# Decoding index matrices at two pieces in three units instead of three in four, in a kernel of cross-attention and a table-decoded FFN

## The chip, the cores and the metric

One core of one Trainium2 chip. The time is that of the device, in microseconds (us), the median of the runs of one kernel. The engines are TensorE (PE, with its weight loads as PEld), VectorE (DVE), ScalarE (ACT), GpSimd (POOL) and SyncE (SP), which issues most DMAs; each runs its own instructions in order and waits for the others by semaphores.

## The reference

A block with two residual steps on x, 1024 rows (4 x 256) of 256:

```python
q = layernorm(x) @ Wq + bq                      # 16 heads of 16
k, v = split(ctx @ Wkv + bkv)                   # 1024 keys
q, k = round to 8 bits per row and head; v = round to 8 bits per column
attn = softmax(q k^T / 4); attn = round to 255 steps of its largest, per row
x = x + tanh(g_xattn) * ((attn @ v) @ Wp + bp)
gate, up, down = lut[gate_idx], lut[up_idx], lut[down_idx]   # 16 values, 688 x 256 indices each
h = layernorm(x)
x = x + tanh(g_ffn) * ((silu(h @ gate^T) * (h @ up^T)) @ down^T)
```

The three weight matrices of the FFN are not given as numbers but as indices into a table of 16 values, and the kernel has to decode them.

## The kernel before

**Units.** The 1024 queries are 8 tiles of 128 rows (NT); a tile has 16 heads (H). A unit u is one head of one tile, u = 16 t + h, 128 units in all. For each unit PE makes the scores of 128 queries and 1024 keys (`scores`, L1004, two products side by side), DVE takes their minimum with a sign change into a bias (`max_unit`, L818), ACT makes the exponentials as 16-bit integers (`exp_unit`, L632), for each two units SP issues one DMA that transposes them (`transpose_probs`, L339), and six units later PE multiplies by v (`times_v`, L1030, LAG = 6). The scores lie in buffers S of PSUM.

**Buffers.** Up to unit TRIPLE there are two score buffers, S[0] and S[1], since S[2] takes the decoded pieces; from TRIPLE on there are three, and scores run two units ahead instead of one. TRIPLE is set by the unit of the last piece: 44 before. The exponentials have three pair buffers up to the same unit and six after it, so at first the exponentials of a pair need the transpose of the pair three earlier to have landed.

**Decode.** The indices of a matrix are loaded as 32-bit integers into the place of the later weights (`idx_sb`), cast to 16 bits on ACT (`indices_to_16_bits`, at the units in TO_16_BITS), written to DRAM (`keep_indices`, KEEPS), and read back so that each row comes to eight partitions (`spread_indices`, SPREADS, two chunks a matrix in the tiles and three DMAs a chunk). The work is then cut into 30 pieces (NP): nine of the gate matrix, nine of the up matrix, twelve of the down matrix. Piece i has a unit, PIECE_AT[i]. In this unit DVE compares the indices with each partition's own number (`mark_places`, L809, two instructions), in the next PE multiplies the marks by the table's values (`decode_weights`, L1093), and in the one after ACT copies the result from PSUM (`store_parts`) and POOL adds its three parts into the weights (`add_parts`).

**Order.** There is no planner: each engine's function calls `beside(u)` once in each unit, and tables of units and heads (slots) say what is done there. What stands in one unit of one engine is queued behind all that stands in earlier ones. SP's queue, too, is written out by hand: for each unit the transpose of a pair, the keep, the spread, the transpose of the next queries, and the store of a finished tile.

**FFN.** Tile p's gate and up products run in tile p + 2 (GU, heads 2 to 9, into bank B), its down products at heads 14 and 15 of the same tile (DOWN, `down`, also into B), DVE's `result` in head RES of the tile after, and SP's store one head later. The first of the next tile's gate products waits for that result, as they share the bank. Before the first tile's gate products all gate and up pieces must be stored, before its down products all 30 pieces.

**Clearing.** The last rows of the padded weights are set to zero on POOL (`clear_weights`), after the cast of all three index matrices and before the first piece is added.

Of the kernel before, what the change touches and what calls it, by code (L numbers as in the profile page):

```python
# [6 lines left out]
def gated_cross_attention_and_lut_ffn(  # L7
# [27 lines left out]
    H = 16  # L35
# [30 lines left out]
    SPREADS = {5: (1, 0), 11: (1, 1), 17: (2, 0), 24: (2, 1)}  # L66

    PIECE_AT = {1 + 4 * i // 3: i for i in range(NP)}
# [12 lines left out]
    with ExitStack() as ctx:  # L81
# [143 lines left out]
        RES, STORE = 1, 2  # L225
# [5 lines left out]
        DOWN = {14: (0, FCH // 2), 15: (FCH // 2, FCH)}  # L231
        IDLE = (0, 4, 10)
        LATE_PV = (2, 6, 8, 13)

# [6 lines left out]
        TO_16_BITS = {0: 1, 2: 2}  # L241
# [47 lines left out]
        KEEPS = {1: 1, 4: 2}  # L289
# [14 lines left out]
        def _(sp):  # L304
# [49 lines left out]

            def spread_indices(m, c):
                sp.wait_ge(kept[m], 16)
                if m >= 2:
                    sp.wait_ge(s["hot_ready"], len([q for q in PIECES if q[0] <= m - 2]))
                cols = slice(CHUNKS[m][c], CHUNKS[m][c + 1])
                for rows, groups, first in SPREAD_PARTS:  # L360
                    n = rows.stop - rows.start
                    sp.dma_start(spread[m % 2][first:first + 4 * n, cols], idx_dram[m, rows, cols].unsqueeze(1).broadcast_to(
                        [n, VG // 2, cols.stop - cols.start])).then_inc(in_spread[m][c], 16)
# [10 lines left out]
            for m in range(1, MATS):  # L374
                sp.dma_start(idx_sb[m], idx[m, :, :]).then_inc(in_idx[m], 16)
# [4 lines left out]
            for u in range(NU):  # L380
# [3 lines left out]
                elif u % 2:  # L384
                    transpose_probs(u // 2)
                if u in KEEPS:
# [6 lines left out]
                if t >= 3 and h == STORE:  # L393
# [6 lines left out]
        def _(pool):  # L400
# [68 lines left out]
            def add_parts(i):  # L469
                m, at, n, rows = PIECES[i]  # L470
                pool.wait_ge(s["parts_stored"], i + 1)
                if i == 0:
                    pool.wait_ge(s["cleared"], 3)
# [38 lines left out]
            def beside(u):  # L512
                t, h = divmod(u, H)
                if u - 2 in PIECE_AT:
                    add_parts(PIECE_AT[u - 2])
                if h == XBIAS:
# [12 lines left out]
            def clear_weights():  # L529
                pool.wait_ge(s["idx16_ready"], MATS)  # L530
                pool.memset(wd[:, FCH - 1, :], 0.0).then_inc(s["cleared"], 1)
                pool.memset(wg[:, :, F:], 0.0).then_inc(s["cleared"], 1)
                pool.memset(wu[:, :, F:], 0.0).then_inc(s["cleared"], 1)
# [20 lines left out]
            clear_weights()  # L554
# [151 lines left out]
        def _(dve):  # L706
# [165 lines left out]
            def beside(u):  # L872
                t, h = divmod(u, H)
                if t >= 3 and h == RES:
# [52 lines left out]
        def _(pe):  # L927
# [169 lines left out]
            def beside(u):  # L1097
# [25 lines left out]
                if t >= 2 and h in DOWN:  # L1123
                    if DOWN[h][0] == 0:
                        pe.wait_ge(s["x1_ready"], t)
                        if t == 2:
                            pe.wait_ge(s["weights_stored"], NP)
                    down(t - 2, range(*DOWN[h]))
                if u - 1 in PIECE_AT:
# [96 lines left out]
```

## Time and profile before

| | |
|---|---|
| time, median of 3 runs | 299.13 us (298.56 to 299.19) |
| profiled execution, its own time | 301.16 us |
| its span, first to last instruction | 299.4 us |
| PE busy | 243.3 us, 81% |
| DVE busy | 241.8 us, 81% |
| ACT busy | 206.5 us, 69% |
| POOL busy | 154.7 us, 52% |
| DMA queue of SP and ACT, share of 16 engines | 93.1% |
| mean granted clock of PE | 0.852 |
| DVE, 128 minima L818 | 153.0 us, 1219 ns each |
| ACT, 128 exponentials L632 | 95.7 + 46.5 us |
| DVE, 60 marking instructions L809 | 34.2 us |

The page cuts the span into 40 slices of 7.5 us and gives each engine's busy share in each as a digit in tenths. PE's granted clock is at its upper level in the first four slices, near half in most of the next thirteen, and at its upper level from the 18th slice on. The tables of groups give for each line of the kernel the busy time, the mean of one instruction, and the idle time of the engine ahead of it with what ended that. DMA share is the mean over 16 DMA engines of the time that their packets took, which can exceed one where packets overlap.

### The profile page before, as it was taken

The numbers are of one execution on the slowest core, as the hardware profiler recorded it, in microseconds if no ns is written. First come the engines' busy times: TensorE is split into PE (matmuls) and PEld (weight loads), VectorE is DVE, ScalarE is ACT, GpSimd is POOL, SyncE is SP. The second block draws the span as 40 slices with busy tenths as digits, with TensorE's granted clock in tenths as the row PEclk, the third lists the DMA queues.
The fourth block names the chain that finished last, engine by engine and source line by source line (L and its number), as shares of the span: only waits on it lengthen the run. The fifth ranks groups of instructions, "written<-read, shape, count | busy, mean of one in ns | idle before, by whom it ended". The sixth has DMA issues, their size and how long they took to land. (4 is left out here: it accounts for less than half of the span.)

```text
span 299.4 us, 7199 instructions
## 1 busy us (share of the span) xinstructions
PE 243.3 (81%) x2672; PEld 170.1 (57%) x2672; DVE 241.8 (81%) x501; ACT 206.5 (69%) x386; POOL 154.7 (52%) x287
## 2 busy tenths in 40 slices
PE   6996068773947577997999999899999989998986
PEld 5752033542524344675567657666667656677874
DVE  4798997993698868998899899899899899873232
ACT  0534088592648574868979979979988988966222
POOL 1576454761286234976676457447447533533320
PEclk9999555557566557599999999999999999999799
DMA  7659999999999999999689999999997999997001
GB/s 260 200 177 191 216 315 222 231 219 195 255 157 244 200 230 207 190 136 190 118 181 228 200 204 195 205 207 212 217 222 164 178 242 192 191 198 155 8 0 36
DMA packets 166710, 56.79 MB, mean 190 GB/s; under 512 B 161554, under 2 KB 164756, under 8 KB 166036
## 3 DMA queue, kind: packets, MB, share of 16 engines
q1 hardware_dynamic: 164096, 54.24, 93.1%
q10 hardware_dynamic: 2580, 2.10, 2.1%
q8 instruction: 21, 0.34, 0.4%
q14 instruction: 13, 0.11, 0.1%
HBM read 13.85 MB, written 2.11 MB: 53 GB/s over the span
## 5 line engine op out<-in xcount | busy, mean ns | idle before, releaser
L818 DVE TENSOR_SCALAR_CACHE_REDUCE ctxT_sb<-S 128x1024 f16<-128x1024 f32 x128 | 153.0, 1219 | 25.1 <-PE S L1004 24.4
L632 ACT ACTIVATE work<-S,ebias 128x1024 uint16<-128x1024 f32 x86 | 95.7, 1114 | 38.9 <-DVE ctxT_sb L818 20.5
L1004 PE MATMUL S<-keysT,qT 64*128 64x512 f16 x256 | 56.4, 439 | 24.2 <-ACT work L632 14.0
L632 ACT ACTIVATE spread<-S,ebias 128x1024 uint16<-128x1024 f32 x42 | 46.5, 1111 | 3.7 <-DVE ctxT_sb L818 3.6
L1004 PEld LDWEIGHTS S<-keysT,qT 64*128 64x128 f16 x256 | 12.5, 95 | 44.0 <-ACT work L632 20.4
L506 POOL TENSOR_TENSOR vT<-vT 128x256 f32<-128x256 f32 x21 | 15.3, 729 | 41.5 <-ACT vT L666 41.5
L482 POOL TENSOR_TENSOR parts<-parts 128x160 f32<-128x160 f32 (+3 forms) x30 | 16.5, 551 | 38.6 <-ACT parts L641 38.6
L809 DVE TENSOR_SCALAR marks<-spread,group_sb 128x1280 bf16<-128x1280 bf16 (+3 forms) x60 | 34.2, 612 | 2.0 <-PE S L1093 1.1
L1062 PE MATMUL B<-yT,wg 128*128 128x128 f32 x144 | 25.8, 302 | 1.2 <-ACT vT L666 0.6
L1093 PE MATMUL S<-pickers,marks 128*128 128x48 bf16 (+1 forms) x536 | 24.7, 207 | 0.0
L1093 PEld LDWEIGHTS S<-pickers,marks 128*128 128x128 bf16 (+1 forms) x536 | 22.2, 113 | 3.6 <-issue 3.1
L1062 PEld LDWEIGHTS B<-yT,wg 128*128 128x128 f32 x144 | 19.2, 194 | 6.0 <-ACT yT L654 2.4
L1062 PE MATMUL B<-yT,wu 128*128 128x128 f32 x144 | 22.4, 279 | 0.0
L1030 PE MATMUL A<-vint,work 128*128 128x16 f16 x240 | 10.7, 172 | 13.5 <-DMA work<-work 9.1
L1030 PEld LDWEIGHTS A<-vint,work 128*128 128x128 f16 x240 | 8.3, 99 | 20.7 <-issue 10.7
L1062 PEld LDWEIGHTS B<-yT,wu 128*128 128x128 f32 x144 | 19.4, 196 | 0.0
L1074 PE MATMUL B<-wd,vT 128*128 128x256 f32 x72 | 18.5, 393 | 0.0
L493 POOL TENSOR_SCALAR nt<-rs,half 128x1 f32<-128x1 f32 x21 | 7.6, 363 | 19.8 <-DVE rs L847 18.4
L1030 PEld LDWEIGHTS A<-vint,spread 128*128 128x128 f16 x336 | 11.8, 96 | 9.4 <-issue 7.8
L632 ACT ACTIVATION_READ_ACCUMULATOR work<-S,ebias 128x1 f32 x86 | 17.1, 199 | 0.0
L510 POOL TENSOR_TENSOR vT<-vT 128x256 f32<-128x256 f32 x21 | 15.4, 732 | 1.7
L1030 PE MATMUL A<-vint,spread 128*128 128x16 f16 x336 | 14.8, 170 | 1.6 <-DMA spread<-spread 0.8
(157 smaller groups left out, 455.0 us busy)
## 6 DMA issues: line engine op xcount, KB each, us to landing
spread<-idx_dram SPq DMA_DIRECT2D x2, 688.0 KB
spread<-idx_dram SPq DMA_DIRECT2D x4, 344.0 KB
idx_dram<-idx SPq DMA_DIRECT2D x3, 344.0 KB, 4.5
ctxT_sb<-ctxT SPq DMA_DIRECT2D x2, 512.0 KB, 3.8
out<-x_sb SPq DMA_DIRECT2D x8, 128.0 KB, 2.3
spread<-idx_dram SPq DMA_DIRECT2D x3, 320.0 KB
x_sb<-x ACTq DMA_DIRECT2D x1, 896.0 KB, 13.1
spread<-idx_dram SPq DMA_DIRECT2D x1, 736.0 KB
```

Of the source, the lines that this page charges most:

```text
L482: pool.tensor_tensor(part(0), part(0), part(1), ALU.add).then_inc(s["sum_step"], 1)
L493: pool.tensor_scalar(nt1[:, :], a[:, :], a[:, 0:1], half2[:, 0:1], ALU.mult, ALU.mult).then_inc(s["newton_step"], 1)
L506: pool.tensor_tensor(gu[:, 1, :], gu[:, 0, :], gu[:, 1, :], ALU.mult).then_inc(s["gated_ready"], 1)
L510: pool.tensor_tensor(h, h, gu[:, 1, :], ALU.mult).then_inc(s["h_ready"], 1)
L632: nc.scalar.activation(probs[pair_buffer(p)][:, j, :], score_buffer(u)[:, :], ACT.Exp, bias=ebias[u % 3][:, :], scale=-1.0, accum_out=psum ...
L809: last = nc.vector.tensor_scalar(target, source, group_sb[:, v:v + 1], None, ALU.is_equal)
L818: nc.vector.tensor_scalar(junk[:, u % 2, :], score_buffer(u)[:, :], math.log(PMAX), None, ALU.add, ALU.min, accum_out=ebias[u % 3][:, :]). ...
L1004: last = nc.tensor.matmul(score_buffer(u)[:, c * HALF:(c + 1) * HALF], qT[t % 2][c * R:(c + 1) * R, h, :], keysT[c * R:(c + 1) * R, h, :], ...
L1030: last = nc.tensor.matmul(O[:, h * D:(h + 1) * D], probsT[pair_buffer(p)][:, j, i, :].bitcast(fp16), vint[:, i, h * D:(h + 1) * D], start= ...
L1062: last = nc.tensor.matmul(bank[:, half + j * P:half + (j + 1) * P], w[:, k, c * P:(c + 1) * P], yT[:, k, :], start=(k == 0), stop=(k == CC ...
L1074: last = nc.tensor.matmul(down_bank(p), h[:, c * P:(c + 1) * P], wd[:, c, :], start=(c == 0), stop=(c == FCH - 1))
L1093: last = nc.tensor.matmul(target, hot[i % HOTS][v][:, first:first + rows], pickers[:, v, :, :], start=(v == 0), stop=(v == VP - 1))
```

## The change

The decode is spread over 45 units instead of 40. PIECE_AT gives two pieces in three units; the last piece has unit 44 instead of 39, so TRIPLE is 50 instead of 44. The spreads stand at units 7, 14, 21 and 29 instead of 5, 11, 17 and 24. The third index matrix (down) is loaded at unit 9 instead of before the first unit, cast at unit 13 instead of 2, and kept at unit 16 instead of 4. The clearing of the down matrix's last rows is taken out of the others' and stands at unit 16; the first piece waits for the other two only. The down products of tile 0 stand at units 48 and 49 (heads 0 and 1 of the fourth tile) instead of 46 and 47, and the result and the store of tile 0 one head later.

```diff
-    SPREADS = {5: (1, 0), 11: (1, 1), 17: (2, 0), 24: (2, 1)}
+    SPREADS = {7: (1, 0), 14: (1, 1), 21: (2, 0), 29: (2, 1)}
-    PIECE_AT = {1 + 4 * i // 3: i for i in range(NP)}
+    PIECE_AT = {1 + 3 * i // 2: i for i in range(NP)}
...
-        RES, STORE = 1, 2
...
+        FIRST_DOWN = {3 * H: DOWN[14], 3 * H + 1: DOWN[15]}
...
+        def result_slot(t):
+            return 1 if t > 3 else 2
...
-        TO_16_BITS = {0: 1, 2: 2}
+        TO_16_BITS = {0: 1, 13: 2}
...
-        KEEPS = {1: 1, 4: 2}
+        LOADS, KEEPS = {9: 2}, {1: 1, 16: 2}
...
-            for m in range(1, MATS):
-                sp.dma_start(idx_sb[m], idx[m, :, :]).then_inc(in_idx[m], 16)
+            load_indices(1)
...
+                if u in LOADS:
+                    load_indices(LOADS[u])
...
-                if t >= 3 and h == STORE:
+                if t >= 3 and h == result_slot(t) + 1:
                     store(t - 3)
...
                 if i == 0:
+                    pool.wait_ge(s["cleared"], 2)
+                if m == 2:
                     pool.wait_ge(s["cleared"], 3)
...
+                if u - 3 in TO_16_BITS and TO_16_BITS[u - 3] == 2:
+                    clear_down()
...
-            def clear_weights():
+            def clear_gate_and_up():
+                pool.wait_ge(s["idx16_ready"], 2)
+                pool.memset(wg[:, :, F:], 0.0).then_inc(s["cleared"], 1)
+                pool.memset(wu[:, :, F:], 0.0).then_inc(s["cleared"], 1)
+
+            def clear_down():
                 pool.wait_ge(s["idx16_ready"], MATS)
                 pool.memset(wd[:, FCH - 1, :], 0.0).then_inc(s["cleared"], 1)
-                pool.memset(wg[:, :, F:], 0.0).then_inc(s["cleared"], 1)
-                pool.memset(wu[:, :, F:], 0.0).then_inc(s["cleared"], 1)
...
-                if t >= 3 and h == RES:
+                if t >= 3 and h == result_slot(t):
                     result(t - 3)
...
-                if t >= 2 and h in DOWN:
+                if t >= 3 and h in DOWN:
                     if DOWN[h][0] == 0:
                         pe.wait_ge(s["x1_ready"], t)
-                        if t == 2:
-                            pe.wait_ge(s["weights_stored"], NP)
                     down(t - 2, range(*DOWN[h]))
+                if u in FIRST_DOWN:
+                    if FIRST_DOWN[u][0] == 0:
+                        pe.wait_ge(s["x1_ready"], 2)
+                        pe.wait_ge(s["weights_stored"], NP)
+                    down(0, range(*FIRST_DOWN[u]))
```

## Rows read from the trace of the kernel before

**Rows 1.** Stretches: us, busy per engine (instructions), PE's granted clock, DMA share, GB/s.

```profile
38.00:130.30 92.30, 64.12 (x831) 41.58 (x830) 76.22 (x144) 61.51 (x115) 48.85 (x86) 0.58 1.11 218
130.30:146.80 16.50, 14.11 (x217) 10.51 (x215) 13.98 (x28) 13.34 (x27) 11.70 (x22) 1.00 1.00 161
146.80:153.80 7.00, 6.39 (x59) 4.05 (x58) 6.79 (x19) 5.53 (x11) 3.22 (x9) 1.00 0.75 154
153.80:157.70 3.90, 3.80 (x41) 2.38 (x41) 3.90 (x10) 3.73 (x7) 3.55 (x6) 1.00 0.63 143
157.70:267.30 109.60, 103.86 (x1176) 72.66 (x1176) 99.75 (x202) 100.79 (x192) 58.61 (x102) 1.00 1.09 204
```

**Rows 2.** Waits of all engines: waiter, releaser, us in total, times, longest.

```profile
ACT work L632 <- DMA work<-work: 15.1, 5, 5.8
```

**Rows 3.** SP's timeline, 30 to 150 us: start, us, line, DMA it issues.

```profile
35.72 0.44 SPq L375 DMA_DIRECT2D wd<-idx  x1
...
38.70 6.45 SPq L324 DMA_TRANSPOSE vint<-vTint  x2
45.20 2.02 SPq L362 DMA_DIRECT2D spread<-idx_dram  x3
47.27 5.39 SPq L339 DMA_TRANSPOSE work<-work  x1
...
56.35 0.57 SPq L352 DMA_DIRECT2D idx_dram<-idx  x1
...
60.86 2.05 SPq L362 DMA_DIRECT2D spread<-idx_dram  x3
63.03 6.39 SPq L339 DMA_TRANSPOSE work<-work  x1
...
72.60 1.78 SPq L331 DMA_TRANSPOSE qT<-qparts  x1
...
106.09 2.35 SPq L339 DMA_TRANSPOSE zq_both<-work  x1
108.53 2.67 SPq L362 DMA_DIRECT2D spread<-idx_dram  x3
111.31 5.76 SPq L339 DMA_TRANSPOSE work<-work  x1
...
119.48 2.04 SPq L339 DMA_TRANSPOSE zq_both<-work  x1
121.64 3.66 SPq L339 DMA_TRANSPOSE work<-work  x1
```

**Rows 4.** Timeline: exponentials of units 12, 28, 30 and 36, idle before in brackets.

```profile
73.04 1.11 ACT L632 ACTIVATE work<-S,ebias 128x1024 uint16<-128x1024 f32 x1 [5.78 <-DMA work<-work]
...
111.61 1.11 ACT L632 ACTIVATE work<-S,ebias 128x1024 uint16<-128x1024 f32 x1 [0.36 <-DVE ctxT_sb L818]
...
119.27 1.11 ACT L632 ACTIVATE work<-S,ebias 128x1024 uint16<-128x1024 f32 x1 [2.65 <-DMA work<-work]
...
131.59 1.11 ACT L632 ACTIVATE work<-S,ebias 128x1024 uint16<-128x1024 f32 x1 [1.39 <-DVE ctxT_sb L818]
```

**Rows 5.** DMA issues: out<-in, KB, us from issue to landing.

```profile
wd<-idx SPq DMA_DIRECT2D x1, 688.0 KB, 6.2
```

**Rows 6.** Marking instructions (busy us, mean ns, idle before); minimum of unit 42.

```profile
L809 DVE TENSOR_SCALAR marks<-spread,group_sb 128x1024 bf16<-128x1024 bf16 x20 | 10.3, 558 | 0.6 <-PE S L1093 0.5
...
142.88 1.23 DVE L818 TENSOR_SCALAR_CACHE_REDUCE ctxT_sb<-S 128x1024 f16<-128x1024 f32 x1 [2.11 <-PE S L1004]
```

**Rows 7.** Timeline: second half of tile 0's down products; result of tile 0.

```profile
152.88 1.54 PE L1074 MATMUL B<-wd,vT 128*128 128x256 f32 x6
...
155.00 0.48 DVE L870 SCALAR_TENSOR_TENSOR x_sb<-B,tg2h,x_sb 128x256 f32<-128x256 f32 x1
```

**Rows 8.** Timeline: scores of units 28 and 50, two products each.

```profile
109.44 0.61 PE L1004 MATMUL S<-keysT,qT 64*128 64x512 f16 x2 [0.26 <-ACT work L632]
...
154.36 0.39 PE L1004 MATMUL S<-keysT,qT 64*128 64x512 f16 x2
```

More of the change, by code:

```diff
@@ L353, in keep_indices, with load_indices @@
                              idx16[:, m, :]).then_inc(kept[m], 16)
+            def load_indices(m):
+                sp.dma_start(idx_sb[m], idx[m, :, :]).then_inc(in_idx[m], 16)
             def spread_indices(m, c):
@@ L553, in _ @@
                 pool.tensor_scalar(wp_sb[:, k, :], wp_sb[:, k, :], vscale[:, k:k + 1], UNIT, ALU.mult, ALU.mult).then_inc(s["wp_scaled"], 1)
-            clear_weights()
+            clear_gate_and_up()
             pool.wait_ge(s["bp_scaled"], 1)
```

## The prediction

> **What bounds the kernel now.** I read the page first (busy shares, the row of the granted clock), then the table of stretches, the waits, SP's own timeline, and last the timeline around single units. A unit is one head of one query tile: scores on PE, a minimum on DVE (L818), an exponential on ACT (L632), and for each two units a transpose by DMA. DVE does 128 such minima and 60 marking instructions for the decode; no other engine has more to do on each unit, so I keep the account on DVE. Its work is the same before and after; what the change can move is DVE's idle time.
>
> The stretches [rows 1] start and end where the minima of units 36, 45, 49 and 52 start. From 38.0 to 130.3 us DVE works 76.22 of 92.30, so 16.1 idle; from unit 36 to 45 it is idle 2.5 of 16.5, from 45 to 49 0.2 of 7.0, from 49 to 52 nothing. Later, to 267.3, it is idle 9.9 of 109.6 and PE 5.7. So the first 36 units are where time lies.
>
> What ends the waits there is the transposes: ACT waits 15.1 us in five times for the landing of one buffer [rows 2]. The exponentials of units 12 and 30 are two of these: 12 starts at 73.04 after 5.78 idle, 30 at 119.27 [rows 4]. SP's timeline says why [rows 3]. From 45.20 to 121.64 its instructions follow each other with gaps of at most 0.11: SP never waits for work. A spread takes 2.02 to 2.67 to be issued, and the transpose behind it 5.39 to 6.39 in the rows shown, together some 8.2. Five such pairs are 41 of the 76.4 us; two transposes of queries (1.78) and two keeps (0.57) leave 31 for ten other transposes, 3.1 each with their gaps, the quickest shown 2.04. So a spread costs the queue 8.2 - 3.1 = 5.1 us, wherever it stands. Up to unit 33 the queue is the bound; after that DVE, ACT and PE are near it together.
>
> **The change, term by term.** All sums are made on the profiled execution: 301.16 us, 1.76 of it outside its span of 299.4. The median of the runs shown is 299.13, 0.7% less; I add the same difference to it.
>
> *A. Units 0 to 36: -4.0.* The index matrix that no longer is loaded before the first unit takes 0.44 of issue at 35.72 [rows 3] and at most its 6.2 us to landing [rows 5]; what lies behind it (the transposes of v, 6.45 long, and the spread at 45.20) comes earlier by an amount between 0.4 and 6.2. I take 2.1, nearer to the lower end, since the 6.2 hold the time in which a second load of the same size is in flight. The same load comes back at unit 9, behind a transpose, and costs the queue the same. The two cancel for all that stands behind unit 9. The keep of matrix 2 moves from unit 4 to 16, the same issue again; its cast on ACT from unit 2 to 13. There the cast waits for the load, and the exponential of unit 14 stands behind it; but this one waits for the transpose issued just ahead of the load anyway, so it loses some 2 or 3 us that the wait of unit 20, behind the next blocked transpose, takes up (ACT is busy 61.51 of 92.3 [rows 1]). SP's keep waits for the cast three units on, with all transposes behind it; by then it is done. The clearing of wd on POOL waits for it too and stands at unit 16, twelve units before the first piece of matrix 2; POOL's free time covers it (48.85 of 92.3 busy [rows 1]), and uncovered it would hold up add_parts, and with it ACT's store two pieces on, by its own length. The first store of decoded weights loses its wait for that clearing, which DVE doesn't see.
>
> Now the spreads. Before, three of the tile spreads stand ahead of the transpose of pair 11, whose issue ends at 106.09 + 2.35 = 108.44. After, at units 7, 14 and 21, three stand ahead of it too, with the same transposes: again 108.4. But now it is the one right behind a spread, and such a one lands late: the transpose issued at 63.03 ends its issue at 69.42, and the exponential that waited for it starts at 73.04, 3.6 later; the one at 111.31 ends at 117.07 and lets unit 30 go at 119.27, 2.2 later. So pair 11 lands at 111 (2.2 to 3.6 after 108.4), and unit 28, which needs its buffer, starts its exponential at 111.1 where it started at 111.61 [rows 4]. From there to unit 36 it took 131.59 - 111.61 = 20.0. In that stretch after has one full piece and half of another less to mark (1.15 each: two instructions of 558 ns [rows 6] plus the gap), and no wait for a spread's transpose (1.4 of the 2.65 in front of unit 30; the rest is the minimum's). 20.0 - 1.7 - 1.4 = 16.9, so unit 36 at about 128.0. Counted by the queue: pair 15 is now behind the last spread, its issue ends near 124, it lands 2.2 to 3.6 later, at 126 to 127.6. I take 127.6: 4.0 early. Bounds: 1, if the last landing takes the 3.6 of unit 12 and the marks behind it add theirs; 7.5, if the transposes between two spreads go half of the way to the 2.04 of the row at 119.48.
>
> *B. Units 36 to 45: +1.7.* Six pieces are left at unit 36 instead of three, 3 x 1.15 = 3.45 more of DVE. Some of it falls into idle time: units 40 to 43 have two score buffers and no pieces now, and DVE idles 2.11 ahead of one minimum there [rows 6]. Of the 2.5 idle I let 1.7 be filled. Bounds 0.9 (all filled) and 3.45 (none).
>
> *C. Units 45 to 49: +0.9.* The third score buffer comes at unit 50 instead of 44. With two, a unit's scores wait for the exponential two before it; 2.5 idle in nine units [rows 1] is what that costs where it shows, and these units have PE's down products taken out. Bounds 0 and 2.
>
> *D. Units 49 to 52: +3.0.* Here the down products of tile 0 arrive: two halves of 1.54 each [rows 7], at units 48 and 49 instead of 46 and 47. Where they were, PE had room and DVE was full (6.79 of 7.0), so taking them away returns nothing. Where they go, PE is busy 3.80 of 3.90 [rows 1]: 3.1 - 0.1 = 3.0. Behind the second half in PE's queue are the transposes of y and the first gate product of tile 1, which also waits for the result of tile 0; that result (0.48, DVE, [rows 7]) moves to unit 50, where DVE has to wait for PE, and ACT's store of y waits for PE's transposes ahead of the exponential of unit 50. All three wait for the same PE work, so it is paid once. Bounds 0.5, if PE can take it early, and 4, if DVE's and ACT's waits add up.
>
> *E. After unit 52: -0.3.* The rest of the tile runs with 9% of DVE idle, and a little of the delay is made good; 0 to -1.
>
> Sum: -4.0 + 1.7 + 0.9 + 3.0 - 0.3 = +1.3, so 302.5 for the profiled execution and 300.4 for the median. Its own range, with terms that miss independently, is 299.5 to 302. The stretch from 157.7 on is as long as before: it has three score buffers in both.
>
> **The rivals.** *The queue runs empty.* Spreads 7 units apart instead of 6 give the transposes one unit more to catch up. Eight without a spread ahead stand before the one for unit 28; if they go half of the way from 3.1 to the 2.04 of 119.48, that landing comes 8 x 0.5 = 4 us sooner and the units go on at the same pace behind it: A is -7.5 instead of -4.0, the sum -2.2 and the time 296.9. For it: DVE's 16.1 idle is there to be had. Against it: no gap in SP's queue for 76 us, and the change takes nothing out of it. It decides at unit 28: an exponential before 108 there. The Trainium skill (DMA: Bandwidth & Descriptors, section Latency and other measured facts) has 261 GB/s for a DMA transpose with a non-contiguous middle dimension; by it the 524 KB of a pair would take an estimated 2.0 us, which the row at 119.48 reaches and the others don't.
>
> *The down products are hidden.* If D costs its lower bound of 0.5, the sum is -1.2, the time 297.9. For it: PE's ends are modelled, and a busy PE may have room. Against it: the same products at units 46 and 47 needed the third buffer to run ahead.
>
> *The clock rises sooner.* Up to 130.3 PE has 0.58 of its clock, after that 1.00 [rows 1]: a pair of score products takes 0.61 at 1.2 GHz and 0.39 at 2.4 [rows 8]. The rise came when PE's long waits for the queue were over. If they are over from unit 20 on, 16 units have 0.22 less on the way from exponential to minimum, at most 3.5: 296.9 to 300.4, around 298.7. The Trainium skill (TensorE: Matmul & The Clock Gate, section HAM oscillation — how this bites in real kernels) has it as a rule that waits for DMA between bursts of products throw the clock back, so fewer waits would give it back; the thinner decode, with less for PE in each unit, speaks against it here.
>
> *It only moves work.* The stalls stay as long, and what units 0 to 36 gain is paid by the three pieces, the products being hidden in part: 299.1.
>
> *The marks wait for their spread.* A spread is sent 7, 6, 7 and 8 units ahead of its first mark instead of 8, 7, 8 and 9. If two come late by 1.3 with the rest as forecast: 303.
>
> **How the numbers follow.** Forecast 0.42, empty queue 0.24, hidden products 0.10, clock 0.08, work only moved 0.11, late spreads 0.05. What a measurement can tell here is about 0.2%, 0.6 us. Slower by more: 0.37 of the forecast, the late spreads and a little of the moved work, 0.45. Within: most of the moved work, 0.05 of the forecast and part of the clock, 0.17. Faster: 0.38. The range of 296.0 to 302.6 reaches across the empty queue, and leaves out its far end and the late spreads.
>
> **What would show it.** A: SP's queue without gaps up to about unit 31, exponentials of units 28 and 36 near 111 and 127.6; a gap in SP's queue before unit 28 shows the rival. B and C: the minimum of unit 49 near 152.4. D: 6.8 instead of 3.9 us from unit 49 to 52, with DVE's result of tile 0 waiting for PE; under 4.5 and the products are hidden. The granted clock: a rise before 120 shows the third rival. From unit 52 to the end the time must be as before; if it isn't, this account misses a stage.

## The result, and the profile after

The changed kernel takes 305.2 us (median of four runs, 303.6 to 308.39) against 299.16 (298.56 to 300.72) for the kernel before measured beside it: 1.0176 times as long, 95% interval 1.0114 to 1.0238. This ratio and those below are taken over the fast runs alone (here without 308.39), so they can differ from the quotient of two medians. The forecast was 300.4 with a range of 296.0 to 302.6, so the sign was right, and the size and the range were wrong. The profiled execution of the changed kernel took 305.42 us, its span is 303.7 and its mean granted clock 0.826 (0.852 before).

The account is best kept by the starts of DVE's minima, one in each unit, read off DVE's timeline of both traces:

| us | before | after | difference | forecast |
|---|---|---|---|---|
| start to unit 0 | 38.02 | 38.95 | +0.93 | 0 |
| units 0 to 14 | 39.06 | 33.44 | -5.62 | |
| 14 to 28 | 33.27 | 33.50 | +0.23 | |
| 28 to 36 | 19.98 | 23.82 | +3.84 | |
| *0 to 36 (A)* | 92.31 | 90.76 | -1.55 | -4.0 |
| *36 to 45 (B)* | 16.44 | 21.34 | +4.90 | +1.7 |
| *45 to 49 (C)* | 7.08 | 7.06 | -0.02 | +0.9 |
| *49 to 52 (D)* | 3.82 | 7.21 | +3.39 | +3.0 |
| 52 to 127 | 112.53 | 111.81 | -0.72 | -0.3 |
| 127 to the end | 29.21 | 26.52 | -2.69 | 0 |
| span | 299.4 | 303.7 | +4.3 | +1.3 |

The table of stretches of the changed kernel, cut at the same units as [rows 1] (us, busy time of PE, PEld, DVE, ACT and POOL with instructions, granted clock, DMA share, GB/s):

```profile
38.95:129.70 90.75, 62.87 (x770) 38.93 (x771) 74.47 (x140) 60.68 (x111) 45.16 (x80) 0.52 1.07 210
129.70:151.05 21.35, 19.13 (x269) 14.91 (x270) 16.55 (x32) 15.15 (x32) 13.56 (x25) 0.82 0.93 168
151.05:158.10 7.05, 4.38 (x62) 2.57 (x62) 6.84 (x18) 5.39 (x11) 4.60 (x11) 0.98 0.73 139
158.10:165.30 7.20, 7.06 (x48) 5.14 (x45) 3.99 (x8) 3.65 (x7) 6.28 (x12) 0.78 0.82 135
165.30:274.90 109.60, 104.58 (x1193) 73.42 (x1192) 100.14 (x207) 100.83 (x192) 57.26 (x100) 1.00 1.08 203
```

Before, DVE worked 13.98 of the 16.5 us from unit 36 to 45, at full clock. Now it works 16.55 of 21.35 and is idle 4.8, while the clock is 0.82. From unit 49 to 52 PE is as full as before (7.06 of 7.20), for nearly twice the time.

*The queue.* SP's timeline of the changed kernel, start, duration, line and the DMA it issues, answering [rows 3]:

```profile
69.49 0.58 SPq L361 DMA_DIRECT2D wd<-idx  x1
70.11 4.60 SPq L336 DMA_TRANSPOSE qT<-qparts  x1
...
94.95 3.70 SPq L336 DMA_TRANSPOSE qT<-qparts  x1
98.74 2.31 SPq L344 DMA_TRANSPOSE ctxT_sb<-work  x1
101.14 2.06 SPq L370 DMA_DIRECT2D spread<-idx_dram  x3
103.30 6.71 SPq L344 DMA_TRANSPOSE zq_both<-work  x1
110.12 2.91 SPq L344 DMA_TRANSPOSE work<-work  x1
113.12 2.39 SPq L344 DMA_TRANSPOSE ctxT_sb<-work  x1
118.24 1.93 SPq L344 DMA_TRANSPOSE zq_both<-work  x1
120.26 2.41 SPq L370 DMA_DIRECT2D spread<-idx_dram  x3
122.78 6.99 SPq L344 DMA_TRANSPOSE work<-work  x1
129.88 2.18 SPq L344 DMA_TRANSPOSE ctxT_sb<-work  x1
```

The transpose of pair 11 (103.30) stands behind a spread, as forecast. The transpose of queries behind the moved load takes 4.60 where the one of [rows 3] took 1.78. A gap stands at 115.51, and the transpose of pair 15 stands right behind the last spread and takes 6.99. ACT's timeline, exponentials of units 12, 28 and 36, answering [rows 4]:

```profile
67.74 1.11 ACT L648 ACTIVATE work<-S,ebias 128x1024 uint16<-128x1024 f32 x1 [0.36 <-DVE ctxT_sb L834]
...
113.66 1.11 ACT L648 ACTIVATE work<-S,ebias 128x1024 uint16<-128x1024 f32 x1 [6.00 <-DMA zq_both<-work]
...
131.94 1.11 ACT L648 ACTIVATE work<-S,ebias 128x1024 uint16<-128x1024 f32 x1 [2.04 <-DMA work<-work]
```

The wait of unit 12 is gone (5.78 before), one of 6.00 stands at unit 28 instead, and unit 36, which waited for DVE before, waits for the last of those transposes.

*The clock.* The table of stretches again, with the cuts where the granted clock changes its level:

```profile
123.70:130.50 6.80, 6.23 (x59) 4.47 (x60) 6.61 (x12) 5.04 (x11) 6.18 (x12) 0.50 1.10 190
130.50:140.70 10.20, 8.27 (x137) 6.28 (x136) 9.06 (x19) 7.05 (x14) 7.86 (x14) 1.00 1.17 199
140.70:147.60 6.90, 6.61 (x63) 5.32 (x64) 3.24 (x7) 5.24 (x12) 3.52 (x8) 0.51 0.92 178
147.60:157.80 10.20, 7.54 (x121) 4.87 (x117) 9.99 (x25) 8.05 (x16) 5.79 (x13) 1.00 0.53 101
157.80:161.20 3.40, 3.40 (x20) 2.59 (x19) 1.54 (x4) 2.35 (x4) 2.90 (x7) 0.50 1.08 152
```

Twice PE works at 2.4 GHz with room to spare (8.27 of 10.20, 7.54 of 10.20), then falls to 1.2 GHz just as it is needed. From 140.70 to 147.60 it is PE that is full, 6.61 of 6.90, and DVE works 3.24. PE's timeline there:

```profile
140.79 1.22 PE L1078 MATMUL B<-yT,wg 128*128 128x128 f32 x4 [0.46 <-ACT vT L682]
141.81 1.06 PE L1078 MATMUL B<-yT,wu 128*128 128x128 f32 x4
...
144.13 1.20 PE L1078 MATMUL B<-yT,wg 128*128 128x128 f32 x4
145.13 1.06 PE L1078 MATMUL B<-yT,wu 128*128 128x128 f32 x4
145.98 0.85 PE L1109 MATMUL S<-pickers,marks 128*128 128x48 bf16 x16
146.76 0.61 PE L1020 MATMUL S<-keysT,qT 64*128 64x512 f16 x2
```

The scores of unit 43 (146.76) stand behind a gate product of tile 0, an up product and the decode of a piece, the first two at 1.20 and 1.06 where e1's timeline has 0.71 and 0.61 at 2.4 GHz, and DVE's minimum of that unit starts at 147.41 after 2.17 of idle. Before, the decode was over by then.

*The down products*, from PE, DVE and ACT in the timeline, answering [rows 7]:

```profile
158.13 2.91 PE L1090 MATMUL B<-wd,vT 128*128 128x256 f32 x6
...
162.20 1.54 PE L1090 MATMUL B<-wd,vT 128*128 128x256 f32 x6
163.78 0.48 DVE L886 SCALAR_TENSOR_TENSOR x_sb<-B,tg2h,x_sb 128x256 f32<-128x256 f32 x1 [0.67 <-PE B L1090]
164.00 0.37 ACT L670 COPY yT<-A 128x256 f32<-128x256 f32 x1 [3.42 <-PE A L1052]
```

The first half falls into the third low spell. *The end*: the stretch from the start of unit 127's minimum, first of the kernel before, then of the changed one.

```profile
270.20:299.40 29.20, 23.59 (x205) 20.79 (x203) 9.21 (x29) 9.62 (x21) 6.98 (x11) 0.94 0.23 50
```

```profile
277.10:303.70 26.60, 21.79 (x205) 19.34 (x204) 9.22 (x29) 9.63 (x21) 6.98 (x11) 1.00 0.22 55
```

The same instructions, 0.94 against 1.00 of the clock: the execution that the forecast was made on had a low spell in its tail.

### The profile page after: what moved, and what is told of

Read it like the earlier page. It is cut to its first block and busy times, and to the rows that moved or that the text cites. A ratio compares the mean times of both kernels' runs of the same rounds, so it can differ in the third digit from the quotient of the medians.

```text
span 303.7 us, 7210 instructions
## 1 busy us (share of the span) xinstructions
PE 248.9 (82%) x2672; PEld 173.0 (57%) x2672; DVE 242.5 (80%) x501; ACT 207.0 (68%) x386; POOL 154.5 (51%) x287
## 5 line engine op out<-in xcount | busy, mean ns | idle before, releaser
L1020 PE MATMUL S<-keysT,qT 64*128 64x512 f16 x256 | 57.9, 451 | 26.8 <-ACT work L648 17.6
L493 POOL TENSOR_TENSOR parts<-parts 128x160 f32<-128x160 f32 (+3 forms) x30 | 15.8, 527 | 50.6 <-ACT parts L657 50.6
L825 DVE TENSOR_SCALAR marks<-spread,group_sb 128x1280 bf16<-128x1280 bf16 (+3 forms) x60 | 35.5, 632 | 3.0 <-DMA spread<-idx_dram 3.0
L1078 PE MATMUL B<-yT,wg 128*128 128x128 f32 x144 | 27.1, 314 | 1.3 <-ACT vT L682 0.6
L1078 PEld LDWEIGHTS B<-yT,wg 128*128 128x128 f32 x144 | 20.3, 204 | 6.1 <-ACT yT L670 2.6
L1078 PE MATMUL B<-yT,wu 128*128 128x128 f32 x144 | 23.3, 287 | 0.0
L1078 PEld LDWEIGHTS B<-yT,wu 128*128 128x128 f32 x144 | 20.3, 204 | 0.0
L1090 PE MATMUL B<-wd,vT 128*128 128x256 f32 x72 | 19.9, 415 | 0.0
```

The source lines that it names most:

```text
L493: pool.tensor_tensor(part(0), part(0), part(1), ALU.add).then_inc(s["sum_step"], 1)
L825: last = nc.vector.tensor_scalar(target, source, group_sb[:, v:v + 1], None, ALU.is_equal)
L1020: last = nc.tensor.matmul(score_buffer(u)[:, c * HALF:(c + 1) * HALF], qT[t % 2][c * R:(c + 1) * R, h, :], keysT[c * R:(c + 1) * R, h, :], ...
L1078: last = nc.tensor.matmul(bank[:, half + j * P:half + (j + 1) * P], w[:, k, c * P:(c + 1) * P], yT[:, k, :], start=(k == 0), stop=(k == CC ...
L1090: last = nc.tensor.matmul(down_bank(p), h[:, c * P:(c + 1) * P], wd[:, c, :], start=(c == 0), stop=(c == FCH - 1))
```

## The experiments

Theory before them: the loss is three things. The spreads come later and stall unit 28; the late decode leaves PE less to do and then too much, at a low clock; the down products stand on a full PE. Rivals are in each expectation. Of each edit the lines that matter are shown; three dots stand for the rest. The stages of all traces, as in the table above (us), with the ratio to the kernel before and its 95% interval:

| | 0-14 | 14-28 | 28-36 | 36-45 | 45-49 | 49-52 | 52-127 | end | ratio |
|---|---|---|---|---|---|---|---|---|---|
| before | 39.06 | 33.27 | 19.98 | 16.44 | 7.08 | 3.82 | 112.53 | 29.21 | 1 |
| after | 33.44 | 33.50 | 23.82 | 21.34 | 7.06 | 7.21 | 111.81 | 26.52 | 1.0176 |
| e1 | 39.15 | 33.50 | 20.00 | 16.37 | 7.08 | 6.86 | 113.11 | 27.63 | 1.0144 (1.0099-1.019) |
| e2 | 37.45 | 32.05 | 19.81 | 17.52 | 7.62 | 3.83 | 112.40 | 26.45 | 1.0002 (0.9967-1.0037) |
| e3 | 35.94 | 35.59 | 20.78 | 16.43 | 7.08 | 3.82 | 112.28 | 27.39 | 0.9964 (0.9927-1.0001) |
| e4 | 33.11 | 39.57 | 18.64 | 20.83 | 7.16 | 8.39 | 112.41 | 26.34 | 1.014 (1.0095-1.0185) |
| e5 | 33.45 | 33.34 | 22.77 | 19.12 | 11.72 | 3.83 | 112.09 | 26.51 | 1.0214 (1.0158-1.0271) |
| e6 | 32.93 | 34.03 | 24.01 | 23.34 | 7.64 | 5.66 | 112.48 | 27.92 | 1.04 (1.0348-1.0452) |
| e7 | 39.33 | 32.37 | 19.36 | 23.12 | 7.19 | 7.81 | 112.14 | 26.56 | 1.0204 (1.0149-1.0259) |
| e8 | 39.11 | 32.89 | 20.04 | 16.37 | 7.08 | 6.42 | 114.30 | 29.23 | 1.0232 (1.0175-1.0289) |
| e9 | 38.59 | 34.79 | 18.40 | 19.62 | 7.08 | 3.82 | 112.38 | 27.60 | 1.0105 (1.0062-1.0148) |
| e10 | 35.95 | 36.73 | 22.54 | 17.44 | 7.08 | 3.82 | 113.40 | 27.18 | 1.0162 (1.0126-1.0198) |
| e11 | 39.94 | 38.58 | 19.78 | 14.05 | 7.07 | 3.83 | 112.44 | 26.24 | 1.0074 (1.0045-1.0103) |
| e13 | 33.06 | 32.76 | 23.90 | 21.39 | 7.07 | 4.94 | 112.30 | 26.95 | 1.0137 (1.0095-1.0179) |
| e14 | 36.82 | 34.42 | 21.24 | 16.36 | 7.08 | 3.82 | 112.83 | 29.12 | 1.0076 (1.0047-1.0105) |
| e15 | 33.48 | 37.24 | 19.66 | 16.37 | 7.08 | 3.83 | 112.44 | 29.22 | 1.0006 (0.998-1.0033) |

Single executions of one kernel lie up to 1.7% from their median (the kernel before, 296.54 to 303.71), and a trace is one of them, so a ratio and a trace's stages need not agree to better than 2 us. The traces of e4 and e13 lie 5.1 and 3.1 us above their medians; unit 0 starts at 41.42 and 42.41 in them, against 38.02 before, so they are read from unit 0 on. The stages themselves vary: before, e1, e2 and e8 run the same program up to unit 36, and from 0 to 36 they take 92.31, 92.65, 89.31 and 92.04.

**The down products alone (e1).**

```diff
+        FIRST_DOWN = {3 * H: DOWN[14], 3 * H + 1: DOWN[15]}
...
```

> The kernel before, with tile 0's down products alone moved to the first two units of the fourth tile (and tile 0's result and store a slot later); pieces, spreads and loads stay. My theory: the two halves stand on a full TensorE there, about 3 us from the start of unit 48 to unit 52, and what they leave behind in the third tile's last units was hidden beside VectorE: 301.5 to 303 us, ratio about 1.01. Rival (the products are hidden, and the 3.4 us seen in the changed kernel come from the decode's late end): within 1 us of before. Second rival (only the moment counts at which the clock stays up): the time follows the clock and not units 48 to 52.

304.11 us, above the 301.5 to 303 expected. Stages up to unit 49 are those of before, 49 to 52 takes 3.04 more. The forecast's term D is confirmed in its size, and where the products were taken out nothing is won (45 to 49: 7.08 both times). The clock has a part in it, as the first half takes 2.72 us:

```profile
154.20 2.72 PE L1078 MATMUL B<-wd,vT 128*128 128x256 f32 x6
...
157.73 1.54 PE L1078 MATMUL B<-wd,vT 128*128 128x256 f32 x6
159.31 0.48 DVE L874 SCALAR_TENSOR_TENSOR x_sb<-B,tg2h,x_sb 128x256 f32<-128x256 f32 x1 [2.95 <-PE B L1078]
```

The second stretch below shows that PE had less to do ahead of them, 6.21 of 8.20 us, and the first that it was at 0.55 of its clock when they came; in the same 8.20 us of the kernel before PE works 7.59, and stays at the upper level.

```profile
153.30:157.00 3.70, 3.57 (x21) 2.56 (x22) 3.06 (x6) 2.42 (x5) 3.29 (x6) 0.55 0.83 60
...
145.00:153.20 8.20, 6.21 (x67) 3.37 (x64) 7.99 (x21) 7.25 (x15) 4.15 (x11) 1.00 0.91 180
```

**The same, with PE kept busy ahead of them (e8).**

```diff
...
+                fill = 24 if u in (46, 47) else 0
+                for i in range(fill):
+                    nc.tensor.matmul(AT[:, 0:P], identb[:, :], identb[:, :], start=True, stop=True)
```

> The kernel before, with tile 0's down products alone moved to units 48 and 49, and 24 idle products of 128x128 on TensorE in each of the units 46 and 47, where the down products were. Without the idle products the move took 1.0144, the granted clock fell to 1.2 GHz where the products start, and their first half took 2.72 us in place of 1.54. Theory of the clock: with units 46 and 47 as full as before the clock stays up, the first half takes 1.54, and the jump of 3.2 us between units 50 and 51 shrinks to about 2: 1.009 to 1.011. Rival (the clock falls for another reason, or the 1.2 us are hidden behind VectorE anyway): 1.014 as before, or more.

```profile
154.17 1.54 PE L1078 MATMUL B<-wd,vT 128*128 128x256 f32 x6
...
156.52 1.54 PE L1078 MATMUL B<-wd,vT 128*128 128x256 f32 x6
158.10 0.48 DVE L874 SCALAR_TENSOR_TENSOR x_sb<-B,tg2h,x_sb 128x256 f32<-128x256 f32 x1 [2.51 <-PE B L1078]
```

As the clock theory has it, the idle products cost units 46 to 49 nothing, both halves take 1.54, and the stage shrinks, though by 0.44 and not 1.2: the first half now starts 0.95 behind the minimum of unit 49 and not 0.21, as the idle products stand ahead of it. The time is 306.39, no gain at all, as the rival has it. This trace has two low spells later, from 247.8 and from 281.9 us; 52 to 127 and the end take 2.8 more than in e1. Why they are there isn't settled.

**Two score buffers for longer (e2).**

```diff
-    TRIPLE = max(PIECE_AT) // 2 * 2 + 6
+    TRIPLE = max(PIECE_AT) // 2 * 2 + 12
```

> The kernel before, with the third score buffer opened at unit 50 in place of 44; nothing else moves. My theory: the stretch from unit 44 to unit 50 runs on two buffers with the decode over, where ScalarE's exponential and TensorE's products turn the buffer round more slowly than VectorE needs it: +0.5 to +2 us, 299.6 to 301.2 us. Rival (VectorE sets the pace with two buffers as with three, as units 45 to 49 of the changed kernel suggest, which lost nothing): within 0.4 us of before.

300.0 us. The trace has 1.08 more from 42 to 45 and 0.54 more up to 49, less gained elsewhere; the ratio shows nothing. The price is at most what its interval allows, 1.1 us.

**The load alone (e3).**

```diff
-        KEEPS = {1: 1, 4: 2}
+        LOADS, KEEPS = {7: 2}, {1: 1, 14: 2}
...
```

> The kernel before, with only the third matrix's index load moved behind unit 7 (narrowed at unit 11, written back at unit 14, its clearing split off); pieces, spreads and down products stay. My theory: the load leaves the first stretch, where SP's queue stands full, and the gain of 4.7 us that the changed kernel has at unit 14 is the gain of thinner spreads and pieces, not of the load: -1 to +1 us. Rival (the load ahead of the units was what delayed the pair transposes): a good part of that 4.7 us shows at unit 14, and 1 to 3 us at the end.

299.79 us, 0.9964, the interval just reaching 1. Units 0 to 14 take 3.12 less, 14 to 36 3.12 more: 92.31 from 0 to 36, to the hundredth what it was. So the load ahead of the units did hold up the transposes, as the rival has it, and the gain comes back later, which points to the queue's total. That the two sums agree to the hundredth is luck, as the same program varies by 3.3 us there.

**Earlier spreads in the changed kernel (e4).**

```diff
-    SPREADS = {7: (1, 0), 14: (1, 1), 21: (2, 0), 29: (2, 1)}
+    SPREADS = {7: (1, 0), 13: (1, 1), 18: (2, 0), 26: (2, 1)}
```

> The changed kernel, with the two spreads of the third matrix issued behind units 18 and 26 in place of 21 and 29 (and the one before behind 13). My theory: the changed kernel's stall at unit 28 (a mark that waits 3.0 us for its spread, and an exponential that waits 6.0 us behind it) comes from spreads that are issued too late for their pieces, so the mark's wait goes, unit 30 starts 3 us or more earlier than in the changed kernel, and the end comes at 301 to 303 us. Rival (SP's queue has the same bytes to move in the same time, so the stall moves and is not removed): unit 36 starts within 1 us of the changed kernel's 129.71 and the time stays at 304 to 306 us.

304.54 us. The rival holds: the wait of unit 28 is now at unit 24, as long as it was,

```profile
107.53 1.11 ACT L648 ACTIVATE work<-S,ebias 128x1024 uint16<-128x1024 f32 x1 [5.94 <-DMA work<-work]
```

and units 0 to 36 take 91.32 in place of 90.76. Unit 36 starts 3.0 us behind the 129.71 of the changed kernel, 2.5 of which this trace has ahead of unit 0.

**The down products put back in the changed kernel (e5).**

```diff
-        FIRST_DOWN = {3 * H: DOWN[14], 3 * H + 1: DOWN[15]}
+        FIRST_DOWN = {3 * H - 2: DOWN[14], 3 * H - 1: DOWN[15]}
...
```

> The changed kernel, with tile 0's down products put back to units 46 and 47 (result and store back too); the thinner pieces, the spreads and the load stay as changed. Moving the down products alone took 1.0144 times the time of before, and the whole change 1.0176. My theory: the down products are most of the loss and the parts add, so 1.000 to 1.008 (300 to 302 us), if the last piece is stored in time at unit 46, which costs PE up to 1 us of waiting. Rival (the decode that ends five units later would hold the products up, so that they cost the same wherever they stand): 1.012 or more, with PE waiting 3 us or more for the stored weights at unit 46.

305.67 us: nothing is won back. 49 to 52 is 3.83 again, but 45 to 49 takes 11.72. PE waits 2.09 us ahead of the first half. The profile names no releaser, but the kernel has PE wait there for all 30 pieces, and POOL's last addition into the weights ends at 153.79. From 154.4 on, 0.5 behind the start of the first half, PE is at 1.2 GHz, and the halves take 2.38 and 1.96:

```profile
153.88 2.38 PE L1090 MATMUL B<-wd,vT 128*128 128x256 f32 x6 [2.09 <-issue]
...
156.97 1.96 PE L1090 MATMUL B<-wd,vT 128*128 128x256 f32 x6
```

So the parts don't add, and by the time the rival holds. A decode that ends at unit 44 makes the down products dear in both places: 45 to 52 takes 15.55 here and 14.27 in the changed kernel, and the ratios don't part the two. This run also parts the clock from the pieces: it is the changed kernel up to unit 45, but its clock stayed up from 127.1 to 154.4, and 36 to 45 took 19.12 in place of 21.34. Three more pieces, with two score buffers, cost 2.7 there at full clock, the low spell 2.2 on top. That is one pair of traces, but the others with the thinner pieces and no idle products go with their clock too: 20.83 at 0.84 (e4), 21.39 at 0.81 (e13), 23.12 at 0.77 (e7). At full clock the pieces are paid on DVE: it works 17.10 us, 3.1 more than before, and is idle for 2.0 instead of 2.5. The stretch of units 36 to 45 in e5:

```profile
128.45:147.58 19.13, 16.05 (x261) 12.32 (x261) 17.10 (x34) 15.35 (x32) 14.07 (x25) 1.00 1.11 188
```

**Idle products in the third tile of the changed kernel (e6).**

```diff
+                fill = 8 if u in (34, 35, 36, 41, 42, 43, 44, 46, 47) else 0
+                for i in range(fill):
+                    nc.tensor.matmul(AT[:, 0:P], identb[:, :], identb[:, :], start=True, stop=True)
```

> The changed kernel, with eight idle products of 128x128 more on TensorE behind its work in each of the units 34 to 36, 41 to 44, 46 and 47; their result is not used. Theory of the clock: the changed kernel loses time from unit 36 to 52 partly because TensorE's granted clock falls to 1.2 GHz there (in three spells from 123.67 to 161.21 us), the thinner decode having left TensorE less to do; with the idle products the clock stays at 2.4 GHz from about 124 on, the first half of the down products takes 1.54 in place of 2.91 us, and the time is 1.5 to 4 us shorter than the changed kernel's: 301 to 303.5 us. Rival (the lower clock costs nothing there, as TensorE only waits, and the idle products take the time that they win): 304.5 us or more.

311.36 us, the slowest of all. Ahead of the down products the clock fell once instead of twice, but units 36 to 45 took 23.34, with PE at 20.11 of 23.40 and 0.85 of its clock:

```profile
132.30:155.70 23.40, 20.11 (x289) 15.97 (x290) 17.35 (x33) 15.44 (x30) 13.49 (x25) 0.85 0.90 143
```

From 49 to 52 the clock stayed up, both halves took 1.54 and the stage 5.66 in place of 7.21. By the time the rival holds. But of the 5.7 us by which this trace is longer than the changed kernel's, 1.9 lie between units 0 and 127; 2.4 lie ahead of unit 0 and 1.4 behind unit 127, where no product was added, and why is not shown. As the clock fell from 36 to 45 in spite of the idle products, the run doesn't tell either what a clock kept up there would have been worth.

**Thin pieces with the old spreads and load (e7).**

```diff
-    PIECE_AT = {1 + 4 * i // 3: i for i in range(NP)}
+    PIECE_AT = {1 + 3 * i // 2: i for i in range(NP)}
...
+        FIRST_DOWN = {3 * H: DOWN[14], 3 * H + 1: DOWN[15]}
...
```

> The kernel before, with two pieces in three units (so the third score buffer at unit 50) and the down products of tile 0 at units 48 and 49; spreads and the third matrix's load stay as before. My theory: the thinner pieces cost something of their own from unit 36 on, as DVE, PE and the clock have less to do in units 0 to 36 and more behind; the spreads' shift only moves a stall. So the time is that of the whole change, 1.014 to 1.02. Rival (the later spreads and their late marks at unit 28 are what eats the gain of units 0 to 28): unit 36 starts 2 us or more sooner than in the changed kernel, and the time is 1.010 or less.

305.61 us, all of the loss without the shifted spreads. There is no stall at unit 28 (28 to 36 takes 19.36), the one at unit 12 is back, and 0 to 36 takes 91.06 against 90.76. The loss is made from unit 36 on, and most of it from 36 to 45, at 0.77 of the clock.

**Pieces at five in seven (e9), four in five (e10) and five in six (e11).**

```diff
-    PIECE_AT = {1 + 4 * i // 3: i for i in range(NP)}
+    PIECE_AT = {1 + 7 * i // 5: i for i in range(NP)}
```

> The kernel before, with five pieces in seven units: the last piece at unit 41 in place of 39, the third score buffer at unit 46 in place of 44; down products, spreads and load stay. My theory: from unit 33 on a piece costs its full length on DVE and what it keeps PE from, so a decode that ends two units later costs about a third of what five units cost: 1.003 to 1.009. Rival (what costs is that the down products and the third buffer are reached, a threshold at which two units do nothing): within 0.002 of 1.

302.44 us, a little more than expected. Two units of decode more, and 36 to 45 takes 3.18 more, a low spell of the clock included (0.91 in that stage); no threshold is needed.

```diff
-    SPREADS = {5: (1, 0), 11: (1, 1), 17: (2, 0), 24: (2, 1)}
+    SPREADS = {4: (1, 0), 10: (1, 1), 15: (2, 0), 22: (2, 1)}
-    PIECE_AT = {1 + 4 * i // 3: i for i in range(NP)}
+    PIECE_AT = {1 + 5 * i // 4: i for i in range(NP)}
```

> The kernel before, with four pieces in five units (the last at unit 37, the third score buffer at unit 42) and the spreads at units 4, 10, 15 and 22: the opposite of the change. My theory: in units 0 to 33 the marks stand beside the queue's waits and cost nothing, so what is taken out of units 34 to 45 is gained: 0.992 to 0.998. Rival (the spreads and transposes in the queue give no room for sooner marks, which then wait for their spreads on DVE ahead of the minima): 1.000 or more.

```diff
+    SPREADS = {4: (1, 0), 9: (1, 1), 14: (2, 0), 21: (2, 1)}
+    PIECE_AT = {1 + 6 * i // 5: i for i in range(NP)}
```

> The kernel before, with five pieces in six units (the last at unit 35, the third score buffer at unit 40) and the spreads at units 4, 9, 14 and 21. My theory: as with four in five, and about as much again: 0.986 to 0.996. Rival (the marks catch up with their spreads, which the queue can't bring sooner): DVE waits 2 us or more for a spread, and 1.000 or more.

304.49 and 301.33 us: my theory fell. In e11 the gain is there, 2.39 from 36 to 45, and units 0 to 36 lose 5.99; DVE's waits say to what.

```profile
DVE marks L809 <- PE S L1093: 11.1, 5, 5.3
```

Five marks wait 11.1 us for PE's decode of an earlier piece, not for a spread as the rival had it. The longest wait, 5.26 at unit 11, ends with a decode that stands in PE's order behind a product with v, and that had waited 5.40 for a pair's transpose: the queue's wait comes to DVE by way of PE. In e10 the marks wait 2.3 us so; the rest of its 2.91 isn't shown, and its 36 to 45 takes 1.00 more than before with fewer pieces, at 0.90 of the clock. Work put beside the queue's waits isn't free: it is in DVE's order ahead of the next minimum. Of the five densities tried, with the spreads as given, that of before is the best.

**All but one of tile 0's down products left out of the changed kernel (e13).** They are six, three a half (the trace counts each as two); five are left out, so tile 0's down step is incomplete.

```diff
-                    down(0, range(*FIRST_DOWN[u]))
+                    if FIRST_DOWN[u][1] == FCH:
+                        pe.wait_ge(s["h_ready"], FG)
+                        nc.tensor.matmul(down_bank(0), hT[:, 0:P], wd[:, 0, :], start=True, stop=True).then_inc(s["down_ready"], 1)
```

> The changed kernel, with eleven of tile 0's twelve... that is, all but one of tile 0's down products left out (one product stands in unit 49), so that part of the computation is missing and only the price of the products at units 48 and 49 is seen. My theory: they cost there what they cost when moved alone, 3 to 4.5 us: 300.8 to 302.5 us, 1.004 to 1.011, and from the minimum of unit 49 to that of unit 52 some 4 us in place of 7.2. Rival (the parts don't add: what the products take is lost anyway to the late decode, the low clock or the other tiles' work): 1.014 or more.

303.46 us, between the two: 49 to 52 is 4.94 in place of 7.21, 2.3 less, still with a low clock. The ratio falls by 0.0039, less than either interval reaches to one side.

**Load and spreads with the old pieces (e14, e15).**

```diff
-    SPREADS = {5: (1, 0), 11: (1, 1), 17: (2, 0), 24: (2, 1)}
+    SPREADS = {6: (1, 0), 12: (1, 1), 18: (2, 0), 25: (2, 1)}
...
```

> The kernel before, with the third matrix's load moved (behind unit 7, narrowed at 11, kept at 14) and the spreads one unit later each: 6, 12, 18 and 25; the pieces and the down products stay as before. My theory: the changed kernel gains 5.6 us from unit 0 to 14 because its queue has less to bring by then, and loses most of it from unit 28 to 36, where the queue has the rest to bring; the queue's sum is the same whatever the pieces do. So here too unit 14 comes 1.5 to 4 us sooner than the 39.06 us of before, from unit 0 to 36 the sum is 91 to 93 us in place of 92.31, and the time is 0.995 to 1.003. Rival (the thinner pieces are what made the loss from unit 28 to 36, and the spreads' order is worth having by itself): unit 0 to 36 in 90 us or less, ratio 0.992 or less. Second rival (marks one unit nearer to their spreads wait for them): DVE waits 2 us or more for a spread, 1.004 or more.

301.4 us, slower beyond its interval, with no mark waiting for a spread: 92.48 from 0 to 36.

```diff
+    SPREADS = {7: (1, 0), 11: (1, 1), 17: (2, 0), 24: (2, 1)}
...
```

> As the one with the load and all spreads moved, but of the spreads only the first is later (7 in place of 5), the others stay at 11, 17 and 24. My theory: the wait of 5.8 us ahead of the exponential of unit 12 goes, as in the changed kernel (unit 14 comes 3 us or more sooner), and comes back in units 14 to 28, since the queue's sum is unchanged: 0 to 36 in 91 to 93 us, 0.995 to 1.003. Rival (the gain stays, since the queue catches up before unit 28): 0 to 36 in 90 us or less, 0.992 or less.

299.43 us. Units 0 to 14 take 33.48, the 5.6 that the changed kernel won, with no piece moved; 14 to 28 give 3.97 back, in the wait of another exponential:

```profile
87.42 1.11 ACT L643 ACTIVATE work<-S,ebias 128x1024 uint16<-128x1024 f32 x1 [5.79 <-DMA work<-work]
```

0 to 36 takes 90.38, a little under what I gave the queue, and the time is that of before. The order isn't free, though. With the pieces of before, e3, e15 and e14 send the same DMAs in three orders and have 0.9964, 1.0006 and 1.0076; the interval of e14 lies above the other two. Its trace is 2.1 us longer than that of e15 from 0 to 36 and within 0.4 of it in each stage behind. No version tried is faster than the kernel before beyond its interval.

## Why the prediction was wrong, step by step

**A was mis-sized, within its bounds of -1 and -7.5: -4.0 forecast, -1.55 seen.** Each trace is one draw, but the three that run the changed program up to unit 36 (90.76, e5 89.56, e13 89.72) lie 1.6 below the four of before in the mean as well. That pair 11 would stand right behind a spread, land late and hold unit 28 was right. Three steps in it were short. *The load cancels out*: not quite. Ahead of unit 0 it gave 1.8 (the transpose of pair 0 is issued 7.45 after the minimum of unit 0 and not 9.25 as before), behind unit 9 it cost 0.6 and another 2.8 on the transpose of queries behind it. *Issue of pair 11 ends at 108.4, landing 2.2 to 3.6 later*: 110.01, and 3.57, the far end; unit 28 at 113.66, not 111.1. *Pair 15 at 126 to 127.6*: 131.86, as the last spread stands right ahead of it and the queue had stood still for 2.7 us behind the late unit 28. The sentence under all three, that a spread costs the queue 5.1 wherever it stands and the others keep their prices, is what the runs correct: behind the moved load the transpose of queries paid too, 4.60 for 1.78. Over the traces without the thinner pieces 0 to 36 takes 89.31 (e2) to 92.65 (e1); e14 and e15 lie at 92.48 and 90.38, and the five with the changed loads and pieces between 89.56 (e5) and 91.32 (e4). Order buys an early unit and sells a later one, and not always at par (e14). The dense e10 and e11 stand apart, at 95.22 and 98.30.

**B failed, outside its bounds of 0.9 and 3.45: +1.7 forecast, +4.90 seen.** This is the largest miss; with the 2.45 of A it took the time out of the range. Pieces were priced on DVE, 3.45 less the idle time they could fill. At full clock 36 to 45 cost 2.7 more (e5), within the bounds, and near the 2.6 of B and C together. The step that failed is a term put at nothing, PE's clock behind unit 36: it was 1.00 there in [rows 1], the sum left it so without a reason, and it was 0.82 in the changed kernel. The low spell cost 2.2 (21.34 against 19.12). The gate and up products of tile 0, in units 34 to 41, have decodes beside them in both kernels; the last decode stands in unit 45 instead of 40, and PE's clock falls among them, so that for 6.90 us PE is the bound. Why the clock falls there is not settled. PE had somewhat less to do ahead of the fall, but e5 had as little and kept its clock, and the idle products of e6 didn't prevent a fall.

**C: +0.9 forecast, nothing seen** from 45 to 49. e2 puts the price of two buffers at 1.08 between 42 and 45 and 0.54 behind, without a difference in its time; part of the 4.90 may be C at another place.

**D had the right size, in part by luck: 3.0 against 3.39 seen and 3.04 alone.** It has two halves of 1.54; the first took 2.91 and 2.72 at the lower clock, and at full clock the stage cost 2.60 (e8), so less of the products was exposed than forecast, and the clock made up for it. What it doesn't say is that undoing it wins nothing back (e5), as terms that share PE don't add.

**"From unit 52 on as before": no.** 3.4 us are missing there, 2.69 of them in the end, where the profiled execution of before had a low spell of the clock. It took 301.16 against the median of 299.13, and I took the excess to lie in all stages alike. Without that end and the start to unit 0, which lies between 36.98 and 42.41 in these traces with no order to it, the differences add up to 6.00 us, and the medians are 6.0 apart, closer than two single traces allow one to expect.

Of the rivals, the empty queue, the hidden products and the sooner clock fell; the objection raised against the last, that a thinner decode gives PE less to do, fits the clock of units 36 to 52, but isn't shown to be its cause. The rival that work only moves had the stalls right (5.78 at unit 12 became 6.00 at unit 28) and the time wrong. Marks did wait for their spread, 3.0 us at unit 28, behind its minimum, but the exponential of unit 28 waited longer for its buffer (6.00).

## What to carry to other kernels

Before moving work out of a stage, ask for each engine, not for the busiest alone, what the stage it goes to holds already: three pieces priced on DVE cost 2.7 us while PE kept its clock and 4.9 where it didn't. Where one queue is the bound, add up its total; a new order mostly moved the stall here, and three orders of the same DMAs lay 0.011 of the time apart. And price a forecast's stages on an execution near the median, looking first at the row of the clock.

## What the runs showed of the hardware

The clock fell behind stretches in which PE had somewhat less to do (8.27 of 10.20 us, 7.54 of 10.20, 6.21 of 8.20 in e1), and no long wait was needed. But it also held where PE had about as little to do: 7.81 of 10.20 us from 132.2 to 142.4 in the kernel before, 8.28 of 10.20 from 137.3 to 147.5 in e5. What decides between the two isn't shown here. PE's waits from 130.5 to 140.7 us of the changed kernel, ahead of a fall (waiter, releaser, us in total, times, longest):

```profile
PE S L1020 <- ACT work L648: 1.4, 2, 1.0
PE B L1078 <- ACT vT L682: 0.2, 1, 0.2
```

The Trainium skill (TensorE: Matmul & The Clock Gate, section HAM oscillation — how this bites in real kernels) explains a kernel's falls of the clock by long waits for DMA between bursts of products; here the longest wait was 1.0 us, and it was for ACT, so the trace differs. Idle products kept the clock in e8, where PE had room. In e6, where it hadn't, the clock fell all the same, and the time rose from 1.0176 to 1.04 of that of before.

The issue of the same DMA had no fixed price. The transpose of queries took 1.78 and 2.01 us in the kernel before and 4.60 and 3.70 in the changed one, with the same bytes. Right ahead of the 4.60 stands the load of 688 KB; ahead of the 3.70 stands a pair's transpose, and what raised that one isn't shown. A pair's transpose took 5.39 to 6.99 right behind a spread and at most 3.85 elsewhere in units 0 to 36 of these two traces.
